# Turning the first tile of an expert loop by TensorE transposes instead of DMA moves and a block transpose

**Profile.** How to read it: one execution, slowest core, us unless ns; L and a number is a source line. 1 busy time by engine, 2 the same in 40 slices (tenths; PEclk the granted TensorE clock), 3 DMA queues, 4 the chain that set the end, 5 groups by cost and what they waited for, 6 DMA issues and landing times.

```text
span 564.1 us, 10124 instructions
## 1 busy us (share of the span) xinstructions
PE 485.9 (86%) x2778; PEld 428.8 (76%) x2779; DVE 401.4 (71%) x620; ACT 200.7 (36%) x484; POOL 214.0 (38%) x242
## 2 busy tenths in 40 slices
PE   0777284649999999999999999999999996888786
PEld 0766284449999999999999999999999983475643
DVE  4898969957777777777777777777777742945754
ACT  0466255513333333333333323333333314234244
POOL 0413416213444334343334444444444228974000
PEclk9999787559999999999999999999999999889899
DMA  8500780467876767666666666666666438100003
GB/s 226 173 1 1 157 183 2 122 166 174 223 213 198 203 194 203 200 199 202 195 205 202 198 190 199 202 201 192 204 200 200 122 92 289 47 1 0 1 0 112
DMA packets 58256, 85.89 MB, mean 152 GB/s; under 512 B 8388, under 2 KB 49476, under 8 KB 58006
## 3 DMA queue, kind: packets, MB, share of 16 engines
q1 hardware_dynamic: 49252, 50.06, 31.9%
q0 software_dynamic: 7952, 35.23, 21.5%
q10 hardware_dynamic: 1026, 0.28, 0.3%
HBM read 42.84 MB, written 10.13 MB: 94 GB/s over the span
## 4 chain that ended last, share of the span: by engine, by line
PE 71%; DVE 14%; DMA 7%; ACT 3%; issue 3%; POOL 1%; SPq 1%; DVEq 0%; ACTq 0%
PE ps L865 65%; PE ps L985 4%; DMA hoods<-turn 4%; DMA k_early<-in_const 2%; DVE stats L1218 1%; DVE turn L1349 1%; PE ps L928 1%; SPq L481 1%; DVE whole_parts L1420 1%; PE ps L1185 1%; DVE hood L1501 1%; DMA hood<-hood 1%; DVE tail L1497 1%; DVE tail L1511 1%; POOL tail_rest L608 1%
## 5 line engine op out<-in xcount | busy, mean ns | idle before, releaser
L865 PE MATMUL ps<-wt_parts,hood_parts 128*128 x852 | 186.1, 354 | 9.5 <-DVE hood_parts L1469 9.2
L865 PEld LDWEIGHTS ps<-wt_parts,hood_parts 128*128 128x128 f32 x852 | 144.4, 191 | 11.0 <-issue 10.3
L1453 DVE STREAM_TRANSPOSE ps<-hood 128x896 f32<-128x896 f32 x71 | 130.0, 1832 | 10.4 <-DMA hood<-hood 5.2
L577 POOL DMA_INDIRECT mixed<-loop_sb,dst_idx x71 | 70.0, 986 | 175.7 <-DVE loop_sb L1459 171.7
L743 ACT ACTIVATE loop_sb<-ps 128x384 f32<-128x384 f32 x71 | 34.9, 491 | 220.8 <-PE ps L865 220.8
L1463 DVE COPY loop_sb<-ps 128x384 f32<-128x384 f32 x71 | 39.5, 557 | 67.3 <-PE ps L985 67.2
L865 PEld LDWEIGHTS ps<-w_sb,loop_sb 128*128 128x128 f32 x426 | 58.6, 191 | 19.6 <-issue 1.0
L865 PE MATMUL ps<-wt_high,hood_parts 128*128 x284 | 72.8, 338 | 0.0
L572 POOL DMA_INDIRECT hood<-hoods,src_idx x48 | 46.8, 976 | 36.4 <-DMA hood<-hood 18.0
L865 PE MATMUL ps<-w_sb,loop_sb 128*128 x426 | 57.2, 270 | 0.7 <-DVE loop_sb L1463 0.7
L865 PE MATMUL ps<-wt_whole,loop_sb 128*128 x142 | 57.3, 484 | 0.0
(11 more groups left out here) (247 smaller groups left out, 651.3 us busy)
## 6 DMA issues: line engine op xcount, KB each, us to landing
hood<-hood SPq DMA_DIRECT2D x190, 112.0 KB
hood<-loop_sb SPq DMA_DIRECT2D x92, 112.0 KB
hoods<-turn SPq DMA_DIRECT2D x4, 1164.0 KB, 17.0
tail<-mixed SPq DMA_DIRECT2D x8, 384.0 KB, 5.8
arena<-in_x SPq DMA_DIRECT2D x4, 384.0 KB, 6.4
w_sb<-in_w SPq DMA_DIRECT2D x1, 1152.0 KB, 15.4
hood<-in_x SPq DMA_DIRECT2D x1, 1152.0 KB, 7.5
out<-hood SPq DMA_DIRECT2D x6, 192.0 KB, 2.1
```

Of the source, the lines that this page charges most:

```text
L577: pool.indirect_dma_start(mixed[:, :], bass.IndirectOffsetOnAxis(ap=dst_idx[:, t:t + 1], axis=0), res[:, t % RING, :], None).then_inc(scat ...
L865: return pe.matmul(o, lhsT, rhs, start=first, stop=last, **more)
L1453: dve.transpose(turned.rearrange("p (k i t) -> p t k i", k=KC, t=QUART), quarters_sb[s % TURN].rearrange("p (t j k) -> p t k j", t=QUART, ...
```

**Starting point.**

| what | value |
|---|---|
| median of 3 runs | 566.83 us (564.59 to 567.74) |
| the profiled execution | 565.96 us, span 564.1 us |
| PE busy, whole span | 485.9 us (86%) |
| DVE busy, whole span | 401.4 us (71%) |
| the loop over tiles (L865, L985), share of the chain that ended last | PE 65% and 4% |
| PE's first matmul of the loop | 120.57 us |

**Task.**

```python
x = x + _L0_conv_ref(_gn(x), ...)      # _gn: normalisation over groups of 3 channels
x = x + _L1_conv_ref(_gn(x), ...)      # spectral block, after the loop that is changed

def _L0_conv_ref(x, ln_g, ln_b, w1, b1, dw, bdw, w2, b2, wg, bg):
    logits = jnp.einsum('bchw,ec->behw', x, wg) + bg[None, :, None, None]
    probs = jax.nn.softmax(logits, axis=1)
    vals, idx = jax.lax.top_k(jnp.transpose(probs, (0, 2, 3, 1)), 2)
    tw = vals / vals.sum(axis=-1, keepdims=True)
    # each expert: normalise over channels, 1x1 conv to 384, depthwise 3x3, gelu, 1x1 conv to 96
    outs = [_expert(x, ...) for e in range(8)]
    return the sum over the two chosen experts of tw * outs
```

**Patch.** Tile 0 is no longer moved and no longer block transposed. TensorE transposes the seven blocks of its gathered rows straight into the two PSUM banks, with the rows read at a stride of seven floats as in `fold`, and signals `hood_turned` itself. Ahead of that it runs three matmuls of constants (128x128 by 128x384, into a bank not otherwise in use then), and behind it two more. SyncE's moves begin with tile 1; the move of tile 2 waits for the folded matrices only and no longer for tile 0 to be turned. GpSimd's fourth gather, which overwrites tile 0's rows, waits for the transposes instead of the moves. The counts that are waited for on `moved` change to fit.

```diff
--- before.py
+++ after.py
@@ -482,15 +482,15 @@
 
             def move(t):
                 sp.wait_ge(gathered[t % SLOT], 16 * (t // SLOT + 1))
-                if t < TURN:
-                    sp.wait_ge(fold_ready, E * J - 3 + 2 * t)
-                    sp.wait_ge(filled, N_FILLED - 1 + t)
+                if t <= TURN:
+                    sp.wait_ge(fold_ready, E * J - 1)
+                    sp.wait_ge(filled, N_FILLED)
                 else:
                     sp.wait_ge(hood_turned, t - 1)
-                for a in range(QUART if t else QUART // 2):
+                for a in range(QUART):
                     sp.dma_start(*quarter(t, a)).then_inc(moved[t % TURN], 16)
 
-            for t in range(TILES):
+            for t in range(1, TILES):
                 move(t)
 
             sp.wait_ge(hood_turned, TILES)
@@ -567,8 +567,10 @@
 
 
             def gather(t):
-                if t >= SLOT:
-                    pool.wait_ge(moved[(t - SLOT) % TURN], 16 * QUART * ((t - SLOT) // TURN + 1))
+                if t == SLOT:
+                    pool.wait_ge(hood_turned, 1)
+                elif t > SLOT:
+                    pool.wait_ge(moved[(t - SLOT) % TURN], 16 * QUART * ((t - SLOT) // TURN + (t - SLOT) % TURN))
                 pool.indirect_dma_start(rows_sb[t % SLOT][:, 0:ROW], None, hoods[:, :],
                                         bass.IndirectOffsetOnAxis(ap=src_idx[:, t:t + 1], axis=0)).then_inc(gathered[t % SLOT], 16)
 
@@ -748,11 +750,6 @@
                     act.activation(hood_t[:, s % 2, :, :], last_bank[:, NEXT:KC - KA, :], ACT.Copy)
                     act.activation(hood_r[:, s % 2, KA:KS, :], last_bank[:, 0:NEXT, :], ACT.Copy).then_inc(hood_high, 1)
 
-            act.wait_ge(gathered[0], 16)
-            act.wait_ge(fold_ready, E * J - 3)
-            act.wait_ge(filled, N_FILLED - 1)
-            for a in range(QUART // 2, QUART):
-                act.dma_start(*quarter(0, a)).then_inc(moved[0], 16)
             for t in range(HEAD):
                 tile(t, t, True)
             with act.Fori(0, ROUNDS // RINGS) as n:
@@ -863,6 +860,10 @@
         def _(pe):
             def mm(o, lhsT, rhs, first=True, last=True, **more):
                 return pe.matmul(o, lhsT, rhs, start=first, stop=last, **more)
+
+            def keep_warm(bank, n):
+                for _ in range(n):
+                    mm(ps[:, bank, 0:3 * 128], ident, k_sb[:, :])
 
             def group_norm(n):
 
@@ -1039,8 +1040,15 @@
             pe.wait_ge(index_ready, 1)
             pe.wait_ge(wt_copied, E * J)
             pe.wait_ge(whole_copied, WHOLE_DVE)
-            pe.wait_ge(filled, N_FILLED)
+            keep_warm(7, 3)
+            pe.wait_ge(filled, N_FILLED - 1)
             pe.wait_ge(ld["w2"], 16)
+            pe.wait_ge(gathered[0], 16)
+            first_row = rows_sb[0].rearrange("p (m k) -> p k m", k=KC)
+            for k in range(KC):
+                last = pe.transpose(ps[:, k // KA, k % KA * 128:(k % KA + 1) * 128], first_row[:, k, :], ident)
+            last.then_inc(hood_turned, 1)
+            keep_warm(7, 2)
             for t in range(HEAD):
                 if t == 1:
 
@@ -1054,10 +1062,6 @@
                 tile(t, t % RING, drain=t >= TILES)
 
 
-
-            def keep_warm(bank, n):
-                for _ in range(n):
-                    mm(ps[:, bank, 0:3 * 128], ident, k_sb[:, :])
 
             keep_warm(5, 12)
             for g in range(NG):
@@ -1448,8 +1452,9 @@
                 if not first or t >= 3:
                     e = dve.value_load(expert[0:1, bass.ds(t - 3, 1)], min_val=0, max_val=E - 1)
                 if not drain:
-                    dve.wait_ge(moved[s % TURN], 16 * QUART * (i * (RING // TURN) + s // TURN + 1))
                     turned = ps[:, 2 * (s % 2):2 * (s % 2) + 2, :].rearrange("p n r -> p (n r)")[:, 0:ROWP]
+                if not drain and not (first and t == 0):
+                    dve.wait_ge(moved[s % TURN], 16 * QUART * (i * (RING // TURN) + s // TURN + s % TURN))
                     dve.transpose(turned.rearrange("p (k i t) -> p t k i", k=KC, t=QUART),
                                   quarters_sb[s % TURN].rearrange("p (t j k) -> p t k j", t=QUART, k=KC)).then_inc(hood_turned, 1)
                 if not first or t >= 3:
```

**Effect.** Faster: a run takes 0.58% less time than it did.

The changed kernel took 563.27 us (median of 20 runs, 558.04 to 566.06), the kernel before in the same runs 566.21 us: a ratio of 0.9942, with a 95% interval of 0.9925 to 0.9959, or about 3.3 us faster. The ratios are worked out from all runs and need not be those of the medians, which differ by 2.9 us in the first timing and by 0.8 us in the second. The gain is small in both, its sign is the same, and its size is open between the two.

The account below looks back on a forecast made before the run. The prediction took TensorE as the bound, waiting for tile 0 at the loop's start and hardly idle afterwards. Earlier start 2.1 plus clock 2.9 gave 5.0 us, less 0.4 for waits: 562.4 us, range 560.4 to 565.6.

Parts of the forecast that it names:

- The shorter path of tile 0: Before the loop: moves and block transpose leave the path to the first matmul, so tile 0 is turned some 2.1 us earlier.
- TensorE stands still waiting for tile 0, and is hardly idle afterwards, so an earlier start reaches the end whole.: Loop start: TensorE waits for tile 0 until 120.57 us, then hardly idles, so any shift of its start reaches the end.
- Three constant matmuls take about 2.0 us at half clock.: Ahead of the transposes: ten such matmuls at 3.39 us full clock, so three at half clock last until 114.6 us.
- Tile 0 is turned 2.1 us earlier and the loop starts at about 118.4 us, 5.9 us after the copy.: Before the loop: seven transposes take 1.9 us, tile 0 is turned at about 116.6, then a split of 1.8 us.
- TensorE has been busy for nearly 6 us when the loop starts, so most of the 2.97 us lost at half clock comes back.: First 26 loop matmuls: 7.43 us against 4.46 for a later 26; an earlier full clock should return most of 2.97.
- Tile 2's moves, no longer held back, keep the next tiles ahead of TensorE.: Early tiles: tile 2's moves freed from tile 0, and 448 KB less to move, should feed the earlier TensorE in time.
- 0.4 us for waits at tiles 3 to 5.: Early loop: 0.4 us taken off the forecast gain for TensorE waits that may appear at these tiles.
- the prediction's bound for no change: Whole kernel: a time within 0.5% of before counts as no change, given a chance of 0.21.

**Why the prediction was right in the total and wrong in its terms.**

**Main cause.** The profile after shows where the time went. Counted from the end of VectorE's last copy of the folded matrices ("the copy" below), the second group of 26 loop matmuls starts at 13.14 us and not at 15.80. Of these 2.66 us, 2.36 are the clock: the first 26 loop matmuls take 5.07 us instead of 7.43, because constants and transposes kept TensorE busy while the clock was at 0.50. Only 0.30 us are an earlier start. But the clock is not the whole cause. With six constant matmuls put into the kernel before, the first 26 matmuls also took 5.07 us, and the kernel took 1.0017 of before (0.9988 to 1.0046). The faster TensorE could keep its gain because tile 2's moves were issued 0.1 us after the copy and no longer 6.3 us after it. With tile 2's moves tied to tile 0 again, and nothing else changed, the kernel was slower than before, 1.0029 (1.0006 to 1.0053). So the gain of the change is a warm first tile together with an earlier feed of tile 2, which becomes possible as tile 0 no longer uses the buffer of moved rows. The shorter path of tile 0, on which the prediction counted for 2.1 us, gave almost nothing in it, since the three constants ahead of the transposes filled the time that it freed. With all five constants left out the loop started 3.9 us earlier than before and the kernel took 0.9928 of before (0.9897 to 0.9959), at least as good as the change.

Point by point:

- **TensorE stands still waiting for tile 0, and is hardly idle afterwards, so an earlier start reaches the end whole.** Right. That an earlier start reaches the end is shown by the kernel with the transposes and no constants: the loop starts 3.9 us earlier (4.11 against 8.04 us after the copy), its last projection ends 4.2 us earlier, and the whole is 0.9928 of before, about 4.1 us.
- **Three constant matmuls take about 2.0 us at half clock.** This step failed: they took 4.18 us. A row with "x10" in 3.39 us was read as ten matmuls. An fp32 matmul of this shape leaves two records: the source issues three and the row says x6, and the twelve after the loop read, in the kernel before,

```profile
465.28 7.93 PE L865 MATMUL ps<-k_sb 128*128 128x384 f32 x24
```

  so one takes 0.66 us at full clock (7.93/12) and 1.4 at half (4.18/3). The transposes leave one record each, and seven took 1.5 us where 1.9 were forecast.
- **Tile 0 is turned 2.1 us earlier and the loop starts at about 118.4 us, 5.9 us after the copy.** It failed with the step before: the loop starts at 7.74 us after the copy, a gain of 0.30. Without the three constants ahead of the transposes it started at 4.12 us, and the kernel took 562.95 us beside 566.28 for the change.
- **TensorE has been busy for nearly 6 us when the loop starts, so most of the 2.97 us lost at half clock comes back.** Right, 2.36 us. The clock was 0.50 from 118 to 120 us and 0.98 from 120 to 122, and the first loop matmul came at 121.49. How long TensorE had been busy when the clock rose was not the same in each execution: 6.2 and 5.6 us from the first constant on in the two profiles of the changed kernel, and 4.1 us with the same work in the one with tile 2's moves tied to tile 0. The Trainium skill, "TensorE: Matmul & The Clock Gate", section "What's actually happening", says that "the default state is throttled, and activity releases the throttle". The traces agree: the first 26 loop matmuls took 7.43 us after TensorE had stood idle for 9.22 us, 6.49 with the transposes alone ahead of them, and 5.07 with constants as well.
- **Tile 2's moves, no longer held back, keep the next tiles ahead of TensorE.** Right, and it carried more than the prediction gave it: in the kernel before, tile 2 was split 1.05 us before TensorE wanted it. Where its move was late again, waits of 0.66 and 0.90 us followed, and the clock, 1.00 in the 4 us before, was 0.69 in the next 4 us. The same page of the Trainium skill, section "HAM oscillation — how this bites in real kernels", tells of waits for DMA after which TensorE starts throttled. This trace agrees in kind, by 2.11 us for six matmuls that otherwise took 1.30, though its waits were far shorter than the 3 to 5 us that the section tells of.
- **0.4 us for waits at tiles 3 to 5.** The size and the place were off. TensorE waited 1.20 us in the first fourteen tiles of the changed kernel, at the sixth and eighth, where it had waited 0.26. In a second profile of the changed kernel it waited 0.87 us, and 1.46 more at the twentieth tile.

The sum: 0.3 + 2.4 us were gained at the start where 5.0 were forecast, and about 1 us went again in waits where 0.4 had been taken off. (The terms 5.0 and 0.4 leave 4.6 us, and the forecast of 562.4 is 4.4 below the 566.8 of before.) From the copy to the last projection of the loop the changed kernel took 351.6 us in one profile and 353.0 in another, the kernel before 352.9 and 353.2: a gain of 1.3 to 1.6 us by the first and about nothing by the second. The times say 3.3 and 1.5 us; the first is just beyond 0.5% of before, the prediction's bound for no change, and the second is within it. That the forecast lay within 1 us of the measured 563.27 is therefore in part luck: the gain at the start was overstated by 2.3 us, and what the times show beyond the profiled loops has no cause in the traces. Single executions differ by as much for reasons of their own. The first pair of profiles shows such a difference: one group of 16 matmuls behind the loop, at 528 us, took 4.57 us before and 2.90 after, at another clock, and the change has no part in it.

**What stays open.** First, the waits at starts of tiles in the changed kernel that no releaser in the trace explains (0.51 and 1.46 us; 1.15 us in the kernel with constants behind the transposes only). They stand at the sixth, twentieth and eighth tile; the last two places are where TensorE's instructions go round the loop body the first time and where they enter it, but that this is the cause was only argued from the place, and the kernel before has no wait there. Second, why two timings of the same changed kernel differ by nearly 2 us. Third, whether the constants behind the transposes give anything: 0.9906 (0.987 to 0.9942) with them and 0.9928 (0.9897 to 0.9959) without.

**What to carry to other kernels.**

Work that only raises the clock belongs behind the first real work and into a gap, not ahead of it on the path. Three constants ahead of seven transposes put 4.18 us on the path. The kernel without any constants took 6.49 instead of 5.07 us for its first 26 matmuls, and it was still the faster one where the two were timed together, with 563.34 us beside 566.28. Before speeding up the first consumer of a pipeline, read how far ahead of it its next tiles arrive (1.05 us here). What exceeds that can be lost, and more: with constants alone 2.36 us were gained and 2.63 us went in waits. Read the cost of one instruction from a row only after holding its count against the source.

**What the runs showed of the hardware.**

- An fp32 matmul of 128x128 by 128x384 leaves two records and takes 0.66 us at full clock (7.93 us for twelve) and 1.4 us at half (4.18 us for three).
- Seven transposes of 128x128 in fp32 took 1.51 us at a clock of 0.50, and 0.90 us where the clock had risen to 1.00 (0.79 over the 2 us around them).
- With the same work on TensorE (three constants, seven transposes, two constants) the clock rose to full speed 6.2, 5.6 and 4.1 us after the first of them, in three profiles.
- Short waits can cost twice: after idle times of 0.66 and 0.90 us, 2 us apart, the granted clock fell to 0.69 in the next 4 us, and the matmuls behind the waits took 1.6 us longer (2.11 for 1.30, 0.64 for 0.33 and 4.93 for 4.46). In the kernel before with constants, waits of 0.59 and 1.03 us left the clock at 1.00 in the 4 us from 130 on. What tells the two apart the runs don't show.
